# A cross-attention and mixture-of-experts layer: the order of one batch's work as a written table

### What is the reference?

```python
Q = (query @ Wq).reshape(b, q_len, G, Hpg, dh)      # query: layer-normed x, (32, 56, 256)
K = (key @ Wk).reshape(b, kv_len, G, dh)            # key, value: ctx_2048, (32, 1500, 256)
V = (value @ Wv).reshape(b, kv_len, G, dh)
Q = Q / math.sqrt(dh)
scores = jnp.einsum('bqghd,bkgd->bghqk', Q, K)
scores = scores + m * rel[None, None, None]
scores = jnp.where(mask[:, None, None, None, :], scores, neg)
w = jax.nn.softmax(scores, axis=-1)
out = jnp.einsum('bghqk,bkgd->bqghd', w, V)
return out.reshape(b, q_len, G * Hpg * dh) @ Wo
...
x = x + _L0_xattn_ref(_layernorm(x, axis=-1), ctx_2048, ctx_2048, mask_BxS2_bf1, ...)
x = x + _L0_ffn_ref(_layernorm(x, axis=-1), ...)
```

### What does the change do?

`batch_order()` and its costs go, and the list is written out. The units start ahead of `st.0` instead of behind `vt.2`, and are spread otherwise; `cx.2` moves from just ahead of `st.10` to just behind `kv.1.1`, `cx.0` from behind `st.1` to behind `last`; `kv.2.1` stands directly behind `kv.2.0`. `mx` keeps the chain on VectorE and the transposes; the copy of the maxima rows into `qb` is an entry of its own, `qm`, behind `st.11`. As `st.11` has no VectorE work, VectorE does chain and copy in the same sequence as before. Since `u.0` now writes `sbk[0]` before `st.0` runs, it gets a wait for the copy out of that bank. No operation is added or removed.

```diff
-def batch_order():
-    cost = {"st": 36, "pv": 41, "kv": 64, "vt": 22, "last": 41, "mx": 15, "qb": 0, "o": 0, "cx": 0}
...
-ORDER = batch_order()
+ORDER = [(w.split(".")[0], *map(int, w.split(".")[1:])) for w in """
+    u.0 st.0 u.1 last o.0 cx.0 u.2 vt.2 u.3 st.1 pv.0 o.1 u.4 kv.0.0 st.2 kv.0.1 u.5 u.6 o.2 pv.1 qb st.3 pv.2
+    st.4 u.7 u.8 pv.3 st.5 u.9 vt.0 u.10 pv.4 u.11 st.6 u.12 cx.1 pv.5 u.13 kv.1.0 o.3 u.14 st.7 u.15 kv.1.1
+    u.16 cx.2 pv.6 u.17 pv.7 u.18 st.8 u.19 vt.1 u.20 st.9 u.21 pv.8 u.22 st.10 u.23 kv.2.0 kv.2.1 pv.9 mx st.11
+    qm pv.10
+    """.split()]
...
-            has = {"st": now, "pv": now, "u": nxt, "qb": nxt, "mx": nxt, "kv": kv, "cx": kv, "last": end, "o": end}
+            has = {"st": now, "pv": now, "u": nxt, "qb": nxt, "mx": nxt, "qm": nxt, "kv": kv, "cx": kv, "last": end, "o": end}
...
                 if u == 0:
                     pe.wait_ge(qs_done, b + 1)
+                    if not isinstance(b, int) or b > 0:
+
+                        pe.wait_ge(qmax_done, b)
...
-            def minus_max(b, p):
+            def minus_max(b):
...
                 nc.vector.tensor_tensor(nparts[:, :, 2], nres, nparts[:, :, 1], ALU.subtract) \
                     .then_inc(nmax_step, 1)
+            def take_max(b, p):
+
                 dve.wait_ge(nmaxT_ready, b + 1)
                 dve.wait_ge(qb_done, b + 1)
                 nc.vector.tensor_copy(qb[p][EXTRA:EXTRA + 3, :], sbkb[EXTRA:EXTRA + 3, 0:QH]) \
...
                     elif w[0] == "mx":
-                        minus_max(bn, (p + 1) % 2)
+                        minus_max(bn)
+                    elif w[0] == "qm":
+                        take_max(bn, (p + 1) % 2)
```

### Where does the old version spend its time?

One profiled execution on the slowest core, in us unless ns is written; L12 is line 12 of the kernel. 1 busy time (PEld: TensorE's weight loads), 2 busy tenths in 40 slices (PEclk: granted clock), 3 DMA queues, 4 the chain that ended last, 5 costly groups with the idle time before them and its releaser, 6 DMA issues.

```text
span 1381.2 us, 27336 instructions
## 1 busy us (share of the span) xinstructions
PE 1262.3 (91%) x8836; PEld 838.6 (61%) x8836; DVE 1024.4 (74%) x1835; ACT 738.8 (53%) x1182; POOL 841.3 (61%) x655
## 2 busy tenths in 40 slices
PE   3704999999999999999999999996999999999998
PEld 2401555555555555555555555446888888888886
DVE  8404787878788787878878787647777777777776
ACT  2500777777777777767677776624333333333332
POOL 5311677787777778777777877104555555555554
PEclk9855999999999999999999999996999999999999
DMA  7796254544445454444545444720000000000000
GB/s 206 168 140 124 57 153 119 156 124 140 133 122 157 117 156 124 134 140 122 157 118 156 124 128 146 307 90 1 1 1 0 14 1 1 13 0 0 13 0 13
DMA packets 80198, 133.72 MB, mean 97 GB/s; under 512 B 9694, under 2 KB 68862, under 8 KB 79359
## 3 DMA queue, kind: packets, MB, share of 16 engines
q1 hardware_dynamic: 80164, 133.28, 35.1%
HBM read 110.12 MB, written 23.12 MB: 96 GB/s over the span
## 4 chain that ended last, share of the span: by engine, by line
PE 76%; DVE 8%; DMA 6%; issue 4%; ACT 4%; SPq 1%; POOL 1%; ACTq 0%; POOLq 0%; DVEq 0%
PE stp L688 18%; PE sbk L510 14%; PE obk L495 11%; PE misc L522 9%; PE stp L482 7%; PE obk L674 5%; PE misc L674 4%; DVE maxp L1077 4%; PE misc L532 3%; ACT probs L726 2%; PE stp L594 2%; DMA q_parts<-attn 2%; DMA qst<-q_parts 2%; PE sbk L691 2%; DMA alive_row<-some 1%
## 5 line engine op out<-in xcount | busy, mean ns | idle before, releaser
L1077 DVE TENSOR_REDUCE maxp<-sbk 112x1 f32<-112x512 f32 (+1 forms) x768 | 487.9, 669 | 116.4 <-PE sbk L510 112.0
L726 ACT ACTIVATE probs<-stp 128x896 f32<-128x896 f32 (+1 forms) x384 | 352.0, 918 | 66.1 <-PE stp L482 63.2
L510 PE MATMUL sbk<-kst,qs 109*112 109x512 bf16 (+1 forms) x768 | 305.2, 404 | 56.0 <-POOL qs L868 46.3
L877 POOL TENSOR_TENSOR cxp<-kvin,cxp 128x1024 fp32r<-128x1024 f32 (+1 forms) x96 | 223.4, 2327 | 107.7 <-ACT cxp L752 107.4
L688 PE MATMUL stp<-x2parts,wgup 128*128 (+1 forms) x1248 | 275.5, 370 | 0.7 <-issue 0.7
L944 POOL TENSOR_TENSOR wgup<-wmoe,wgup 128x512 fp32r<-128x512 f32 x106 | 136.8, 1291 | 195.5 <-ACT wgup L815 195.5
L688 PEld LDWEIGHTS stp<-x2parts,wgup 128*128 128x128 f32 x1248 | 236.0, 189 | 22.7 <-issue 1.0
L495 PE MATMUL obk<-probs,vaug 128*32 128x224 f32 (+1 forms) x3072 | 225.1, 365 | 2.4 <-ACT probs L726 0.4
L510 PEld LDWEIGHTS sbk<-kst,qs 109*112 109x112 bf16 x768 | 99.0, 129 | 194.6 <-DVE maxp L1077 116.4
L482 PE MATMUL stp<-qb,kst 109*128 109x224 bf16 (+1 forms) x1536 | 212.1, 260 | 0.7 <-DVE qb L1050 0.7
L522 PE MATMUL misc<-cxp,wkvp 128*128 128x512 f32 (+1 forms) x576 | 194.1, 448 | 19.5 <-POOL cxp L913 16.8
(11 more groups left out here) (123 smaller groups left out, 1395.8 us busy)
## 6 DMA issues: line engine op xcount, KB each, us to landing
kvin<-ctx_tr SPq DMA_DIRECT2D x33, 1500.0 KB, 6.3
kst<-k_parts SPq DMA_DIRECT2D x64, 192.0 KB
k_parts<-kparts SPq DMA_DIRECT2D x64, 128.0 KB, 3.4
kst<-k_parts SPq DMA_DIRECT2D x64, 128.0 KB
kst<-k_parts SPq DMA_DIRECT2D x32, 178.5 KB
qst<-q_parts SPq DMA_DIRECT2D x12, 448.0 KB, 15.5
wmoe<-w_moe SPq DMA_DIRECT2D x2, 2688.0 KB, 20.6
wmoe<-w_moe SPq DMA_DIRECT2D x2, 2304.0 KB, 14.6
```

Of the source, the lines that this page charges most:

```text
L510: pe.matmul(sbk[u % 2][0:TQ, 0:ks], qs[n][:, q * TQ:q * TQ + TQ], kst[n][:, q // 2, k0:k0 + ks], start=True, stop=True).then_inc(s_ready, 1)
L726: nc.scalar.activation(probs[c % 2][0:ks, :].rearrange("k (a n) -> k a n", a=2), stp[c % 2][0:ks, :, 0:448], ACT.Exp).then_inc(exp_done, 1)
L877: nc.gpsimd.tensor_tensor(dst[1][:, :, 0:ks], src, dst[0][:, :, 0:ks], ALU.subtract) \
L1077: nc.vector.tensor_reduce(maxp[:, q, t:t + 1], sbk[w[1] % 2][0:TQ, 0:THIRD[t][1]], AX_X, ALU.max).then_inc(max_done, 1)
```

### How fast was the old version?

| what | value |
|---|---|
| time, median of 3 (lowest, highest) | 1384.02 us (1382.91, 1385.68) |
| profiled execution: time, span | 1383.06 us, 1381.2 us |
| PE busy, share of the span | 1262.3 us, 91% |
| VectorE, ScalarE, GpSimd busy | 74%, 53%, 61% |
| batches in steady state | about 105 to 870 us of the span |
| from 450 to 600 us: PE, DVE, ACT, POOL busy | 148.58, 118.21, 107.92, 116.30 us of 150 |
| granted clock from 450 to 600 us | 1.00 |
| copies of the maxima into `qb`, two batches in succession | at 500.20 and 524.43 us |

### Did it help?

Change in run time: -1.7%.

| | before | after |
|---|---|---|
| time, median (lowest, highest) | 1383.55 us (1382.91, 1385.68) | 1361.03 us (1358.86, 1361.77) |
| ratio to before, 95% interval | | 0.9832 [0.9815, 0.9849] |
| span of the profiled execution | 1381.2 us | 1357.0 us |

The change made the kernel 22.5 us faster. The profiled execution of the kernel after was the fastest of its four, 2.2 us under the median; that of the kernel before lay 0.5 us under its own.

What follows compares the result with a forecast made beforehand. It took TensorE to bound the attention stage (busy 148.58 of 150 us); short waits won at 0.43 us a batch over 30 batches give 13 us, so 1384 - 13 = 1371 us, 8 in 10 between 1363 and 1382.

Steps and rivals of the forecast that it cites:

- short waits: Attention stage, TensorE's path: waits hidden by the busy share, the only thing the change can win; 0.3 to 0.55 us a batch.
- the distances of successive starts: Units close behind others, waiting for VectorE's maximum: values step 0.69 not 0.51 us late, unit 0.62 not 0.38; about 0.18 + 0.24.
- the copy of the maxima as an entry of its own: VectorE's copy of the maxima rows, listed separately: claimed to change nothing.
- hardly a wait left: Walk of the new list with the same durations: units use the batch's start, where VectorE idled 1.2 and 1.7 us.
- values steps that wait for an exponential: Values of the batch's end, on TensorE: some 0.15 us a batch to win, from 0.6 us in the wait list.
- a gain of 0.43 us a batch: Attention batch: the value used from a loss of 0.3 to 0.55 us; over 30 batches 13 us.
- the 0.57 us that it had read: Waits reaching TensorE in one batch: about 0.18 + 0.24, with some 0.15 for values at its end.
- The sum: Walk of the new list with fixed durations: unit 0.25, scores 0.39, values 0.51, projection half 0.85, maximum 0.65 us.
- The risk that was named: Early cx.2 on ScalarE: context load 1.5 us late stalls TensorE some 0.7 us a batch, 1392 us; slower 0.12.

### Why was the prediction right in direction and too small?

**The main cause.** The attention stage is bound by TensorE from end to end, and a batch of it became 0.80 us shorter, from 24.21 to 23.41 us, 31 times between the first and the last; that is 24.7 us between these two steps, against 24.2 us by the spans of the two profiled executions and 22.5 us by the medians. It has three parts, each on TensorE's own sequence:

- 0.32 us a batch: the two halves of the third key/value projection, kv.2.0 and kv.2.1, became neighbours. The kernel before with this one exchange (pv.9 behind kv.2.1 instead of between the halves) took 23.89 us a batch, and 1373.5 instead of 1384.2 us. 0.27 us of it is in the stretch itself (2.49 to 2.22 us from st.10 to mx, same matmuls, no wait): changing TensorE from the projection to the values and back costs time of its own. The remaining 0.05 us is the batch's first values step, whose exponential comes earlier (it starts 0.56 instead of 0.61 us behind st.0).
- 0.29 us a batch: less waiting for VectorE's maxima. With each maximum taken over 256 columns alone, which shortens it from 0.65-0.69 to 0.42 us, the kernel before gained 0.42 us a batch and the kernel after 0.13 us. By the medians of the same four kernels it is nearer 0.20 us.
- 0.80 - 0.32 - 0.29 = 0.19 us a batch is left. Read from starts, and not tested: the first values step now has u.1 ahead of it and no wait (0.05 us more), the unit behind vt.2 comes 0.05 us earlier. The last 0.1 us was not isolated; it is hardly more than the 0.07 us by which the profiled execution may differ from the median, and the parts may also overlap by some hundredths.

**What the prediction had right.** It forecast faster, because TensorE's 99% busy share hides short waits that lie directly on the path. It read two of them from the distances of successive starts (0.69 instead of 0.51 us, 0.62 instead of 0.38 us), together 0.42 us a batch, and 0.42 us is what the kernel before gained with shortened maxima. Of the copy of the maxima as an entry of its own it said that it changes nothing: VectorE's sequence is indeed the same, and the copy takes 0.63 us in both; it was not timed alone.

**What it had only nearly right.** It found "hardly a wait left" in the new order; 0.13 us was left, where TensorE's transposes of the maxima wait for VectorE's chain. It gave 0.15 us to values steps that wait for an exponential; `last` started 0.61 us behind st.0, where a values step directly behind a scores step with its exponential ready starts 0.47 to 0.49 us after it, so 0.13 us is seen. It then forecast a gain of 0.43 us a batch out of the 0.57 us that it had read, without saying which wait would stay. The waits did give about 0.4 us (0.29 and some 0.1 us); that this part came out so close is partly luck.

**The step that failed.** "No matmul goes away, so the change can only win the short waits." The sum priced each entry by one duration (a projection half, which is three matmuls, 0.85 us) wherever it stands, and so put the change of neighbours at nothing. A projection half of 476 columns costs 0.82 to 0.84 us between other kinds of matmul, and two side by side cost 1.47, not 1.66 us; the values step behind them takes 0.43 instead of 0.51 us. The term that is missing is 0.27 us a batch, 8 us in all; with it, 0.43 + 0.27 = 0.70 us a batch are 21.7 us over 31 batches, close to the 22.5 us that were measured. The trace of the kernel before has the halves as neighbours only ahead of the steady part, at a granted clock of 0.50, where the six matmuls take 2.72 us, so it gave no price to compare with; the diff, which moved pv.9 by one place, was the only hint.

**The risk that was named cost little.** The early third cut of the context was to meet its load and stall TensorE some 0.7 us a batch if the load came 1.5 us late. The load started 9.8 us behind st.0 and landed 6.4 us later. ScalarE waited 0.3 to 0.6 us for it in some batches, and in three of 29 this made a values step 0.09 to 0.13 us late.

**The risk that was not named was larger.** In this order the units' places and the other entries' places are not two separate changes. With the new places of the other entries and units placed by the old rule the kernel took 1454.2 us, 71 us more than before; with the new places of the units and the other entries as before it took 1403.6 us, 20 us more. VectorE collides with GpSimd in both; that this is the cause was tested in the first alone. There VectorE's product o.3 (two inputs in SBUF) started inside GpSimd's cut of the context and took 1.74 instead of 0.38 us; the maxima behind it were late, TensorE stood 1.48 us, and in 13 of 29 batches then ran some 3 us at a granted clock of 0.50. Moving that one product to a stretch where GpSimd is idle brought 1454.2 down to 1384.4 us. In the second the copy of the queries took 1.06 instead of 0.38 us beside GpSimd, and the unit behind it came 0.68 us late; a values step also waited 0.38 us for its exponential. The Trainium skill, page "SBUF — State Buffer", section "Who interferes with whom", says that VectorE and GpSimd share a pair of SBUF ports which works as an exclusive lock, and that a VectorE instruction with two inputs in SBUF contends with a GpSimd instruction that reads SBUF. By that rule o.3, started second, had to end behind GpSimd's cut: the trace agrees, with 520.64 us for the one and 520.39 us for the other. The page also says that a maximum taken by `tensor_reduce` does not contend on this chip; the maxima out of PSUM took 0.63 to 0.69 us in every kernel with full maxima, beside GpSimd's instructions and without them, which agrees.

### What carries over to other kernels?

Where TensorE is shown as 99% busy, take the time of its batch from the starts of successive matmuls, and price an entry by its neighbours as well: same kinds side by side are cheaper, and the trace of another order of the same kernel shows by how much. Before a VectorE instruction that reads two SBUF operands, or copies from SBUF to SBUF, is moved in a written order, look at what GpSimd does at that time, for it can last as long as GpSimd's instruction, and a late maximum can then stop TensorE. And don't judge such a table by halves: here each half alone was slower than the kernel before, and the whole was faster.

### What did the runs show of the hardware?

- A change of TensorE between kinds of matmul is not free even where no semaphore is waited for: kv.2.0, pv.9, kv.2.1 took 0.82 + 0.51 + 0.84 us, and kv.2.0 with kv.2.1, then pv.9, 1.47 + 0.43 us. What in TensorE costs it was not looked into.
- A short stand can cost more than itself. In the kernel with the units placed by the old rule TensorE stood 1.48 us, its granted clock went on at 1.00 for over a microsecond, was 0.50 (the level of 1.2 GHz) from 523 to 526 us, and was 1.00 again (2.4 GHz) from 527 us on. A scores step in that stretch took 0.93 instead of 0.55 us. The same stand in 16 of 29 batches had no such stretch behind it; what decides it is not shown. With waits of up to 0.5 us a unit, in the kernels before and after, the clock stayed at 1.00 from 160 us on to the end of the batches.
- A VectorE product of 128x224 fp32 took 0.38, 0.60 or 1.74 us in these kernels, by its position against GpSimd's instructions; the same copy of 109x896 bf16 took 0.38, 0.60, 1.01 or 1.16 us. Only the change from 1.74 to 0.38 us was tested by moving the one instruction.
